# Low weight passes of two heads' queries on the two 64-row halves of the array, with moved places

**Trace summary.** The page is one execution under the profiler, slowest core; times in us unless marked ns, Lnnn a source line. Parts: engine busy times, 40 slices in busy tenths (PEclk is TensorE's granted clock), DMA queues, the critical chain, the costliest instruction groups (busy, mean ns, idle before and its releaser), DMA issues.

```text
span 1705.7 us, 38440 instructions
## 1 busy us (share of the span) xinstructions
PE 1617.2 (95%) x12676; PEld 1439.7 (84%) x12676; DVE 1331.4 (78%) x3105; ACT 888.2 (52%) x1618; POOL 732.7 (43%) x678
## 2 busy tenths in 40 slices
PE   6789999999999999999999999999999999999988
PEld 3678888888898888889888888988888988888877
DVE  3787888878888888787887878878788788787852
ACT  3455555555555555555455555555555555555533
POOL 1544444444443444444354444444444444444310
PEclk9899999999999999999999999999999999999999
DMA  8000000000000000000000000000000000000042
GB/s 219 5 4 13 12 9 12 8 8 12 12 12 9 8 12 8 12 12 11 11 8 12 9 12 12 9 12 8 8 12 12 12 9 8 12 9 12 10 124 82
DMA packets 45092, 34.40 MB, mean 20 GB/s; under 512 B 10320, under 2 KB 40976, under 8 KB 44880
## 3 DMA queue, kind: packets, MB, share of 16 engines
q1 hardware_dynamic: 40976, 29.94, 6.3%
q0 software_dynamic: 4096, 4.20, 1.4%
HBM read 21.24 MB, written 12.88 MB: 20 GB/s over the span
## 4 chain that ended last, share of the span: by engine, by line
PE 75%; DVE 15%; issue 5%; ACT 4%; DMA 1%; POOL 0%; DVEq 0%; ACTq 0%; POOLq 0%
PE resid L959 12%; PE ring L895 10%; PE resid L926 7%; PE ring L947 5%; PE ring L876 4%; PE ring L907 4%; PE ring L864 3%; PE ring L831 3%; PE ring L949 3%; DVE rot_c L1202 3%; PE ring L832 3%; DVE rot_s L1203 2%; PE ring L911 2%; DVE gn_st L1241 2%; ACT rot_s L624 2%
## 5 line engine op out<-in xcount | busy, mean ns | idle before, releaser
L514 POOL TENSOR_TENSOR q_t<-rot_c,rot_s 128x512 f32<-128x512 f32 x192 | 244.4, 1273 | 281.2 <-DVE rot_s L1203 277.3
L514 POOL TENSOR_TENSOR kr<-rot_c,rot_s 128x512 f32<-128x512 f32 x192 | 243.6, 1275 | 228.5 <-DVE rot_s L1198 183.4
L959 PE MATMUL resid<-fc,hid 128*128 128x192 f32 x1536 | 279.4, 331 | 0.7 <-ACT hid L674 0.4
L959 PEld LDWEIGHTS resid<-fc,hid 128*128 128x128 f32 x1536 | 248.6, 190 | 18.0 <-ACT hid L674 9.8
L895 PE MATMUL ring<-q_t,k_t 128*128 128x128 f32 x1536 | 192.0, 279 | 0.9 <-DVE rot_s L1198 0.9
L895 PEld LDWEIGHTS ring<-q_t,k_t 128*128 128x128 f32 x1536 | 183.0, 193 | 9.4 <-issue 6.5
L623 ACT ACTIVATE rot_s<-ring 64x512 f32<-64x512 f32 x192 | 114.0, 594 | 138.0 <-PE ring L832 135.8
L614 ACT ACTIVATE k_t<-ring 128x512 f32<-128x512 f32 x192 | 104.6, 596 | 151.3 <-PE ring L864 151.3
L674 ACT ACTIVATE hid<-ring,fc_b 128x512 f32<-128x512 f32 x192 | 131.9, 687 | 97.5 <-PE ring L949 95.9
L947 PE MATMUL ring<-x_t,fc_hi 128*128 128x512 f32 x576 | 176.8, 415 | 1.4 <-DVE x_t L1293 1.4
L1202 DVE TENSOR_TENSOR rot_c<-ring,cos_q 128x512 f32<-128x512 f32 x192 | 131.5, 685 | 50.5 <-ACT rot_s L624 50.5
(11 more groups left out here) (157 smaller groups left out, 3484.3 us busy)
## 6 DMA issues: line engine op xcount, KB each, us to landing
out<-res SPq DMA_DIRECT2D x32, 192.0 KB, 2.0
out<-res SPq DMA_DIRECT2D x32, 96.0 KB
out<-res SPq DMA_DIRECT2D x32, 91.5 KB
emb<-in_table,ids POOLq DMA_INDIRECT x128
sin_q<-in_sin_t SPq DMA_DIRECT2D x6, 256.0 KB, 7.4
sin_k<-in_sin_t SPq DMA_DIRECT2D x3, 512.0 KB, 6.7
sin_k<-in_ain_t SPq DMA_DIRECT2D x4, 384.0 KB, 5.4
sin_q<-in_ain_t SPq DMA_DIRECT2D x4, 384.0 KB, 6.5
```

Source lines behind the costliest of these rows:

```text
L514: nc.gpsimd.tensor_tensor(o, rot_c[:, n % 3, :], rot_s[:, n % 3, :], ALU.add).then_inc(s_rot, 1)
L959: last = mm(hb[t // 2][:, (t % 2) * D:(t % 2 + 1) * D], hid[:, m, t * P:(t + 1) * P], fc2[:, m, :], start=False, stop=m == NF - 1, skip_gr ...
```

**Starting point.**

| what | value |
|---|---|
| time, median of 3 runs | 1709.29 us (1708.90 to 1709.87) |
| the profiled execution | 1707.57 us, its span 1705.7 us |
| TensorE matmul busy | 1617.2 us (95%) |
| VectorE busy | 1331.4 us (78%) |
| ScalarE busy | 888.2 us (52%) |
| GpSimd busy | 732.7 us (43%) |
| chain that ended last | TensorE 75%, VectorE 15%, issue 5%, ScalarE 4% |
| query passes, high and low (L831, L832) | 192 each |
| granted TensorE clock, mean | 0.993 |

**Reference program.**

```python
low = embed_table[input_ids]                       # (32, 512, 64)
h = einsum('bsr,dr->bsd', low, proj_up)            # width 192
x = layernorm(h)
Q = xpos((x @ Wq).reshape(B, T, 6, 128), +1)       # rotary with decay
K = xpos((x @ Wk).reshape(B, T, 6, 128), -1)
V = (x @ Wv).reshape(B, T, 6, 64)
scores = einsum('bihd,bjhd->bhij', Q, K) * 128 ** -0.5 * decay_mask
out = einsum('bhij,bjhv->bihv', scores, V)
g = groupnorm_per_head(out) * gn_weight + gn_bias  # moments over 64 channels and 512 tokens
h = h + (g * silu(x @ Wg)) @ Wo
y = layernorm(h)
patch = gelu(y[:, 6:] @ fc1_w.T + fc1_b) @ fc2_w.T + fc2_b
cls = routed_experts(y[:, :6])                     # argmax of two routes per class token
h = h + concat([cls, patch], axis=1)
```

**Patch.** A new function `project_queries` makes both query products of a pair at one place. Each keeps its high pass over 128 rows. The low pass of the first head uses rows 0 to 63 of `w_lo` with rows 0 to 63 of `norm_t`; that of the second head uses rows 64 to 127 of `w_lo` with `norm_up`, a copy of rows 0 to 63 of `norm_t` on partitions 64 to 127, that ScalarE makes for each sequence. The product of `w_lo` with the remainders is left out. The order of work moves at several places: the second query of each pair stands beside the first, the group-norm moments of pairs 0 and 2 come later, and one turn of the embeddings comes after a piece of the hidden layer.

```diff
@@ ring_jobs @@
     jobs = [value(2), value(3), rotary(1, 0)] + turned[0] + [rotary(1, 1), sums[0]]
-    jobs += scores[0] + [gate(0), states[0]] + [("x2_t_ready", c, 2, BACK) for c in range(2)] + [rotary(1, 2), outs[0], sums[1]]
-    jobs += [rotary(1, 3), hidden(0), rotary(2, 0), hidden(1), gate(1), gn(0)] + turned[1] + [states[1]]
-    jobs += [hidden(2), rotary(2, 1)] + [("emb_t_ready", 0, 1, NEXT)] + [hidden(3)] + scores[1]
-    jobs += [gate(2)] + [("ln1_steps", 0, 4, NEXT)] + [hidden(4), rotary(2, 2), outs[1], sums[2]]
-    jobs += [hidden(5), rotary(2, 3), ("norm_t_ready", 0, 1, NEXT), gn(1), rotary(0, 0, NEXT)] + turned[2]
+    jobs += scores[0] + [gate(0), states[0]] + [("x2_t_ready", c, 2, BACK) for c in range(2)] + [rotary(1, 2), rotary(1, 3), outs[0], sums[1]]
+    jobs += [hidden(0), rotary(2, 0), hidden(1), gate(1)] + turned[1] + [states[1], gn(0)]
+    jobs += [hidden(2), rotary(2, 1), hidden(3), ("emb_t_ready", 0, 1, NEXT)] + scores[1]
+    jobs += [gate(2)] + [("ln1_steps", 0, 4, NEXT)] + [hidden(4), rotary(2, 2), rotary(2, 3), outs[1], sums[2]]
+    jobs += [hidden(5), ("norm_t_ready", 0, 1, NEXT), gn(1), rotary(0, 0, NEXT)] + turned[2]
     jobs += [states[2], rotary(0, 1, NEXT)] + scores[2] + [rotary(0, 2, NEXT), rotary(0, 3, NEXT), outs[2], gn(2)]
     jobs += [value(0, NEXT), value(1, NEXT)]
     while len(jobs) % RING:
@@ norm_evac (ScalarE) @@
                 act.wait_ge(s_normT, b + 1)
+                nc.scalar.activation(norm_up[R:P, :], bank_of("norm_t_ready", 0)[0:R, :], ACT.Copy)
                 nc.scalar.activation(norm_t[:, :], bank_of("norm_t_ready", 0)[:, :], ACT.Copy).then_inc(s_normt, 1)
@@ body (ScalarE) @@
+                if has_back:
+                    gelu(b, 3)
                 if has_next:
                     emb_evac(i + 1)
-                if has_back:
-                    gelu(b, 3)
@@ project (TensorE) @@
                 if p == 0 and e == 0:
                     pe.wait_ge(s_normt, i + 1)
                 o = take(pe, i - turn, "rotary_products", NE * p + e)
-                if e < 2:
-                    keys = slice(p * PC, p * PC + KC)
-                    for k in range(2):
-                        tok = norm_t[:, (2 * e + k) * P:(2 * e + k + 1) * P]
-                        part = o[:, k * KC:(k + 1) * KC]
-                        mm(part, tok, w_hi[:, keys], start=True, stop=False)
-                        last = mm(part, tok, w_lo[:, keys], start=False, stop=True)
-                else:
-                    at = slice(p * PC + e * DK, p * PC + (e + 1) * DK)
-                    mm(o[:, :], w_hi[:, at], norm_t[:, :], start=True, stop=False)
-                    last = mm(o[:, :], w_lo[:, at], norm_t[:, :], start=False, stop=True)
+                keys = slice(p * PC, p * PC + KC)
+                for k in range(2):
+                    tok = norm_t[:, (2 * e + k) * P:(2 * e + k + 1) * P]
+                    part = o[:, k * KC:(k + 1) * KC]
+                    mm(part, tok, w_hi[:, keys], start=True, stop=False)
+                    last = mm(part, tok, w_lo[:, keys], start=False, stop=True)
                 last.then_inc(s_proj, 1)
+
+            def project_queries(i, p, turn=0):
+
+                at = [slice(p * PC + e * DK, p * PC + (e + 1) * DK) for e in (2, 3)]
+                o = []
+                for j in range(2):
+                    o.append(take(pe, i - turn, "rotary_products", NE * p + 2 + j))
+                    mm(o[j][:, :], w_hi[:, at[j]], norm_t[:, :], start=True, stop=False)
+                mm(o[0][:, :], w_lo[0:R, at[0]], norm_t[0:R, :], start=False, stop=True)
+                mm(o[1][:, :], w_lo[R:P, at[1]], norm_up[R:P, :], start=False, stop=True).then_inc(s_proj, 2)
 
             def project_v(i, t, turn=0):
                 tok = norm_t[:, t * P:(t + 1) * P]
@@ body (TensorE) @@
                 turn_states(i, 0)
                 if has_back:
                     turn_x2(b)
-                project(i, 1, 2)
+                project_queries(i, 1)
                 outputs(i, 0)
                 key_values(i, 1)
-                project(i, 1, 3)
                 if has_back:
                     hidden(b, 0)
                 project(i, 2, 0)
                 if has_back:
                     hidden(b, 1)
                 project_gate(i, 1)
-                gn_moments(i, 0)
                 turn_keys(i, 1)
                 turn_states(i, 1)
+                gn_moments(i, 0)
                 if has_back:
                     hidden(b, 2)
                 project(i, 2, 1)
+                if has_back:
+                    hidden(b, 3)
                 if has_next:
                     turn_embeddings(i + 1)
-                if has_back:
-                    hidden(b, 3)
                 scores(i, 1, 0)
                 scores(i, 1, 1)
                 project_gate(i, 2)
...
                     gram_products(i + 1)
                 if has_back:
                     hidden(b, 4)
-                project(i, 2, 2)
+                project_queries(i, 2)
                 outputs(i, 1)
                 key_values(i, 2)
                 if has_back:
                     hidden(b, 5)
-                project(i, 2, 3)
                 if has_next:
                     turn_norm(i + 1)
                 if has_back:
...
                 scores(i, 2, 1)
                 residual(i, 0)
                 if has_next:
-                    project(i + 1, 0, 2, NEXT)
+                    project_queries(i + 1, 0, NEXT)
                 if has_back:
                     second_layer(b, 2)
-                if has_next:
-                    project(i + 1, 0, 3, NEXT)
                 outputs(i, 2)
                 if has_back:
                     second_layer(b, 3)
+                out_project(i, 0, (0, 1))
                 gn_moments(i, 2)
-                out_project(i, 0, (0, 1))
                 if has_next:
                     project_v(i + 1, 0, NEXT)
                 out_project(i, 1, (0, 1))
@@ body (VectorE) @@
                 rotary(i, 2, 0)
+                gate_product(i, 1)
                 head_moments(i, 0)
-                gate_product(i, 1)
```

More of the change, by code:

```diff
@@ L143, in build @@
         norm_t = sb("norm_t", [P, T], f32r)
+        norm_up = sb("norm_up", [P, T], f32r)
         gram = sb("gram", [P, 2, R], f32r)
@@ L1076, in _ @@
             pe.wait_ge(s_tab, FILLS * NP)
-            for e in range(NE):
+            for e in range(2):
                 project(0, 0, e, NEXT)
+            project_queries(0, 0, NEXT)
             project_v(0, 0, NEXT)
```

**Estimate beforehand.** TensorE, busy 95% of the span, was taken to bound the kernel. From 1709 us, 10 us for the tiling and 30 us for the moved places came off, giving 1669 us, range 1650 to 1696 us.

**After the run.** Faster: a run takes 2.2% less time than it did.

The changed kernel takes 1671.88 us (1667.54 to 1673.81, median of 4 runs) against 1709.26 us before: a ratio of 0.978 with a 95% interval of 0.9762 to 0.9797, or 37.4 us less. The profiled execution took 1667.54 us, its span 1665.7 us; the mean granted clock was 0.991 (0.993 before).

A forecast was written before the change was run, and what follows sets the result against it.

The forecast's parts named there:

- The tiling saves 10 us: Low passes of queries: three fewer passes a sequence, 0.70 us, less four mode changes, 0.40 us; 10 us in all.
- Two thirds of the moments' wait, 30 us: TensorE ahead of the group-norm moments: of 46.9 us of waiting, two thirds over all places are won, 30 us.
- Some 0.4 us of the wait stays, now for the ring bank: Moments of pair 0: TensorE arrives at about 815.8, the rotation holding their bank ends at 816.2; some 0.4 us stays.
- The extra copy on ScalarE falls into idle time: ScalarE, each sequence: the added copy of about 0.6 us falls into idle time, so nothing is added to the sum.
- Slower, with halves that run one after the other: Low passes: halves run in turn, mode changes cost 13 us, the old wait only moves; about 1722 us, chance of slower 0.07.

**Why the prediction was right in its total and wrong in its parts.**

**The main cause.** The time fell by 37.4 us because TensorE, which sets the end, waits less for VectorE and ScalarE; the tiling gave nothing. With all moves kept and both low passes back on all 128 rows, the kernel took 1669.2 us, not slower than the change at 1671.88 us. The gain is in the order of the work: the moved moments and embeddings alone, with the queries left apart, gave 21.0 us (1688.04 against 1709.03), and the queries put together and tiled, with the other places as before, gave 16.1 us (1692.89).

**"The tiling saves 10 us": wrong.** The prediction counted three saved passes of 0.23 us a sequence and four changes of mode at 0.10 us. The passes were right: with both low passes on the same 64 rows, so that they could not overlap, the kernel took 25.5 us longer than the change. The changes of mode were mis-sized. Against the kernel with full low passes, the first half pass starts 0.09 us later after the high passes at each of three pairs (0.64 against 0.55 us, or 0.58 against 0.49). With both low passes on the same half, the second one starts 0.34 us after the first, where full low passes start 0.22 to 0.23 us apart. So an entry costs about 0.20 us and not 0.10. The exit to the column-tiled outputs (64 of the array's columns at a time) costs nothing new, as predicted: they start 0.32 us after a half pass and 0.33 us after a full one. The exit to the second layer, a product on the full array, costs 0.08 us at once (0.32 against 0.24 us) and 0.10 us more until the outputs behind it, not 0.10 in all. Three entries and this exit make about 0.8 us a sequence, not 0.40, which is more than three passes give (0.66 to 0.70 us).

**"Two thirds of the moments' wait, 30 us": too much, and other waits made up for it.** The wait of TensorE ahead of the group-norm moments fell from 46.9 to 25.6 us, 21 us and not 30. In one turn the stretch with the moments of pair 0 lost 0.30 us and that of pair 2 lost 0.23 us, together 17 us over 32 turns. Two more waits that the prediction did not name went away: 0.35 us in the stretch with the turn of the embeddings, which had stood where VectorE was not yet done with splitting them, and 0.29 us ahead of the second layer, which needs the last hidden piece; ScalarE now makes that piece earlier because the second query's halves are swapped earlier. Together these two are 0.64 us, or 20 us over 32 sequences. The rows of the kernel before show both: on TensorE's timeline the turn of the embeddings starts 0.40 us after a product whose successor normally follows after 0.12, and among the page's costliest groups the weight loads (PEld) of the second layer wait for ScalarE's hidden piece (L674).

```profile
818.68 0.28 PE L828 MATMUL ring<-w_lo,norm_t 128*128 128x256 f32 x1
819.08 0.65 PE L778 MATMUL ring<-ident,emb_split 128*128 128x128 f32 x4
```

```profile
L959 PEld LDWEIGHTS resid<-fc,hid 128*128 128x128 f32 x1536 | 248.6, 190 | 18.0 <-ACT hid L674 9.8
```

The list of TensorE's waits names VectorE's split only twice (5.0 us) over 32 turns, because the matmuls' modelled ends cover most of the gap; the second stands on the page only as idle time of the weight loads (9.8 us).

**"Some 0.4 us of the wait stays, now for the ring bank": right in its mechanism, a little short in size.** It is 0.58 us, and its releaser is indeed the key rotation that used the bank before. The prediction let the second query's rotation start 0.5 us earlier; counted from the start of pair 1's queries it starts after 4.78 us (836.24 to 841.02) instead of 5.07 (807.78 to 812.85), so 0.29 us earlier. ScalarE swaps this query's halves only behind its copy of the attention, which waits for the outputs; a swap ahead of that copy was not tried.

```profile
807.78 0.48 PE L831 MATMUL ring<-norm_t,w_hi 128*128 128x512 f32 x1
```

With the queries together but the moments at their old place that wait was 0.57 us, and with the moments moved but the queries apart 0.82 us (0.89 before). So moving the moments of pair 0 behind the transposes was nearly useless: it exchanged one wait for another on the same engine. The earlier queries made the wait shorter.

**"The extra copy on ScalarE falls into idle time": right.** The stretch that holds the copy takes 8.92 us a turn with it, and the same without it in the kernel with full low passes.

**Slower, with halves that run one after the other: did not happen.** The half passes start 0.01 us apart.

So the total was foretold within 3 us (1669 against 1671.88), and that was luck: 10 us of it were put down to a cause that gave nothing, the moments' wait gave 21 us instead of 30, and 20 us came from waits that were not seen.

**What to carry to other kernels.**

A saved pass has to be weighed against all the changes of the array's mode around it, by the gaps in the trace at entry, behind the first pass, and at exit towards the kind of product that follows; here, with passes of 0.23 us and neighbours in two other modes, the overlap only broke even. Where an in-order engine sets the end, look for its waits from start to start of its instructions, and among the weight loads, since modelled ends hide gaps of a few tenths of a microsecond. When a product is moved to give its input time, look up which job held its new ring bank: here the bank's old user finished later than the input did.

**What the runs showed of the hardware.**

Entering the 64-row mode cost 0.09 us ahead of the first half pass and about 0.11 us behind it (0.34 against 0.23 us). Leaving it for column-tiled products cost no more than leaving full passes for them (0.32 against 0.33 us), and leaving it for full products cost 0.08 us (0.32 against 0.24) plus 0.10 us later on (2.14 against 2.04). The weight loads show what goes with it. The changed kernel, ahead of its first half pass (836.88) and of the second layer (817.88):

```profile
836.88 0.18 PEld L839 LDWEIGHTS ring<-norm_t,w_lo 64*128 64x128 f32 x1 [0.37 <-issue]
...
817.87 0.79 PEld L966 LDWEIGHTS resid<-fc,hid 128*128 128x128 f32 x5 [0.24 <-issue]
```

The same places with full low passes, whose products start at 791.62 and 821.70:

```profile
791.39 0.19 PEld L838 LDWEIGHTS ring<-norm_t,w_lo 128*128 128x128 f32 x1
...
821.47 0.91 PEld L965 LDWEIGHTS resid<-fc,hid 128*128 128x128 f32 x5
```

In these rows, where the mode stays, the weights are loaded 0.23 us ahead of their product; where it changes, the load starts with the product. That the load of 0.18 us is what an entry pays (about 0.20 us) fits these rows, but no run shows it by itself. The Trainium skill says under "TensorEngine Tiling (Array Packing)", Key Properties, that a change of the tiling mode drains the engine while different tiles can work in parallel. The traces agree with both: with these loads, and with half passes that start 0.01 us apart.

The queries side by side also slowed VectorE: its second product of the query rotation (both inputs in SBUF) rose from a mean of 691 to 800 ns, and stayed at 694 ns with the moves alone. The timeline of VectorE in the changed kernel, and that of GpSimd:

```profile
869.00 0.68 DVE L1207 TENSOR_TENSOR rot_s<-rot_s,sin_q 128x512 f32<-128x512 f32 x1
869.60 0.68 DVE L1206 TENSOR_TENSOR rot_c<-ring,cos_q 128x512 f32<-128x512 f32 x1
870.20 1.37 DVE L1207 TENSOR_TENSOR rot_s<-rot_s,sin_q 128x512 f32<-128x512 f32 x1
```

```profile
869.76 1.27 POOL L515 TENSOR_TENSOR q_t<-rot_c,rot_s 128x512 f32<-128x512 f32 x1 [1.83 <-DVE rot_s L1207]
```

The product at 869.60, which reads PSUM, kept its 0.68 us beside GpSimd's addition; the one at 870.20, with two inputs in SBUF, ended 0.54 us after the addition did (871.57 against 871.03) and took twice its time. The Trainium skill states under "SBUF — State Buffer", in "SBUF: two separate sides", that such an instruction and a GpSimd instruction hold a shared pair of ports in turn, each for its whole length. The trace agrees: those 0.54 us are near the 0.60 us from one product's start to the next. No run here shows that the 0.69 us reached the end: the moments after it no longer waited.
